# Turned pieces of a 256 MB adjacency matrix loaded from GpSimd instead of SyncE

### Which function is being tuned?

```python
def gnn(x, adj, W):                                   # x is the layer-normed input
    A_hat = adj + jnp.eye(adj.shape[0])
    d = jnp.sum(A_hat, axis=1) ** (-0.5)              # needs all of a row before it can be used
    return jax.nn.relu((d[:, None] * A_hat * d[None, :]) @ (x @ W.T))

x = x + gnn(layernorm(x), adj, W)
x = x + ffn(layernorm(x))                             # slice weights (softmax, 8 heads x 64), mixing, back
```

### What was edited?

All C pieces are loaded by GpSimd, in order among its other work; N pieces stay on SyncE, and both have semaphores of their own. A C piece no longer holds 256 consecutive rows: two pieces of a half block of 512 rows take turns in groups of 32 rows, and a partition holds 8 consecutive rows of a group. The source of one DMA has dimensions 8 (groups of 32 rows, 64 rows apart) x 32 rows x 256 columns; runs are still 1 KB, 256 of them in a DMA, and each partition is still written with 8 KB on end.

```diff
-                    for a in (0, 2, 1, 3):            # SyncE
-                        c0 = p.J * BK + a * WC
-                        src = adj[r0:r0 + PR, c0:c0 + WC].rearrange("(u q) c -> q u c", q=Q)
-                        sp.dma_start(raw[Q * a:Q * (a + 1), p.slot, :].rearrange("q (u c) -> q u c", c=WC), src)\
-                            .then_inc(a_in[p.slot], 16)
+            def load(p):                              # GpSimd
+                if p.prev is not None:
+                    pool.wait_ge(piece_v, p.prev + 1)
+                    if p.prev < n1:
+                        pool.wait_ge(piece_a, p.prev + 1)
+                r0 = p.K * BK + p.h * HB + 32 * p.r
+                for a in (0, 2, 1, 3):
+                    c0 = p.J * BK + a * WC
+                    at = adj[r0:r0 + 1, c0:c0 + WC]
+                    src = bass.AP(at.tensor, at.offset, [[64 * N, 8], [N, 32], [1, WC]])
+                    pool.dma_start(raw[Q * a:Q * (a + 1), p.slot, :], src).then_inc(g_in[p.slot], 16)
...
+            for row in first_plan:
+                for u, pieces in row:
+                    if u:
+                        for p in pieces:
+                            load(p)
+            for _, _, pieces in second_plan[:2]:
+                for p in pieces:
+                    load(p)
...
             for i in range(U2):
...
+                if i + 2 < U2:
+                    for p in second_plan[i + 2][2]:
+                        load(p)
                 if i >= 2:
                     for k in tile_steps[i - 2]:
                         slice_step(k)
```

```diff
-                        wait_step(pe, deg_v, "total", K)
...
-                        pe.matmul(bank_d[:, 0:4 * UP], same_q[:, :, :].rearrange("p a q -> p (a q)"), total[:, :],
-                                  start=True, stop=True).then_inc(deg_t.sem, 1)
+                        wait_step(pe, deg_v, "row1", K)
...
+                        cols = bank_d[:, 0:NW].rearrange("p (m r) -> p m r", r=2)
+                        for r in range(2):
+                            pe.matmul(cols[:, :, r], by_col[:, r, :], mid[:, :], start=(r == 0), stop=False,
+                                      skip_group_check=True)
+                        for t in range(2):
+                            pe.matmul(bank_d[:, 4 * t:4 * t + 4], by_nat[:, t, :], group[:, :], start=False, stop=False,
+                                      skip_group_check=True)
+                        for h in range(2):
+                            pe.matmul(bank_d[:, NW + T4 * h:NW + T4 * (h + 1)], by_row[:, h, :], high[:, :], start=False,
+                                      stop=False, skip_group_check=True)
+                        pe.matmul(bank_d[:, NW:2 * NW], ident[:, :], nsum[:, :], start=False, stop=True,
+                                  skip_group_check=True).then_inc(deg_t.sem, 1)
...
-                    own = bass.AP(at.tensor, at.offset, [list(at.ap[0]), [WC + Q, UP], [1, Q]])
-                    dve.tensor_tensor(own, own, ident[Q * a:Q * (a + 1), Q * a:Q * (a + 1)].unsqueeze(1)
-                                      .to_broadcast([Q, UP, Q]), ALU.add).then_inc(diag_done, 1)
+                    part = slice(2 * Q * p.h, 2 * Q * (p.h + 1))
+                    at = raw[part, p.slot, 32 * p.r:]
+                    for u in range(UP):
+                        own = bass.AP(at.tensor, at.offset + u * (WC + 1), [list(at.ap[0]), [64, 4], [8, 4]])
+                        ins = dve.tensor_tensor(own, own, own_m[part, :, :], ALU.add)
+                    ins.then_inc(diag_done, 1)
...
-                    dve.tensor_tensor(row_st[:, :], acc[(f + 2) % 4][:, :], rows[:, f, :], ALU.add).then_inc(fin_sums, 1)
+                    for to, got, had in zip(natural(row_st[:, :]), streamed(acc[(f + 2) % 4][:, :]), streamed(rows[:, f, :])):
+                        ins = dve.tensor_tensor(to, got, had, ALU.add)
+                    ins.then_inc(fin_sums, 1)
```

More of the change, by code:

```diff
@@ L69, in __init__ @@
     def __init__(self):
-        self.n, self.held, self.count = 0, {}, {}
+        self.n, self.held, self.count = 0, {}, {"N": {}, "C": {}}
     def piece(self, slots, at, kind, K, h, r, J, m):
         slot = at % slots
-        self.count[slot] = self.count.get(slot, 0) + (64 if kind == "C" else 16)
-        p = Piece(self.n, slot, self.held.get(slot), self.count[slot], kind, K, h, r, J, m)
+        count = self.count[kind]
+        count[slot] = count.get(slot, 0) + (64 if kind == "C" else 16)
+        p = Piece(self.n, slot, self.held.get(slot), count[slot], kind, K, h, r, J, m)
         self.held[slot] = self.n
@@ L184, in gnn_slice_ffn @@
         junk = sb("junk", [P, WC])
-        same_q = sb("same_q", [P, AG, Q])
         same_r = sb("same_r", [P, Q])
         group = sb("group", [P, AG])
+        top_e = sb("top_e", [P, 2, 4])
+        mid = sb("mid", [P, 4])
+        mid_by = sb("mid_by", [P, 2, 4])
+        low = sb("low", [P, 2, 4])
+        high = sb("high", [P, 4])
+        own_m = sb("own_m", [P, 4, 4])
         half = sb("half", [P, 1])
@@ L193, in gnn_slice_ffn @@
         csum = sb("csum", [P, 4 * UP])
[L194 to L198, removed]
+        by_col = row_st[:, 0:2 * P].rearrange("p (r m) -> p r m", r=2)
+        by_nat = row_st[:, 2 * P:4 * P].rearrange("p (r m) -> p r m", r=2)
+        by_row = nat[:, 2:4, :]
+        rsq = sb("rsq", [P, 2 * NW])
+        dall = sb("dall", [P, 2 * NW])
+        dsel = dall[:, 0:NW]
         dcol = sb("dcol", [P, TILES])
@@ L221, in gnn_slice_ffn @@
         a_in = [sem(f"a_in{i}") for i in range(SLOTS)]
+        g_in = [sem(f"g_in{i}") for i in range(SLOTS)]
         piece_a = sem("piece_a")
@@ L240, in gnn_slice_ffn @@
         prep_a = Steps(sem("prep_a"), "sqrt")
-        deg_v = Steps(sem("deg_v"), "nsum csum spot total inv dsel scaled dcol")
+        deg_v = Steps(sem("deg_v"), "nsum csum col0 col1 nat0 nat1 row0 row1 inv scaled dcol")
         deg_t = Steps(sem("deg_t"), "sums")
@@ L263, in gnn_slice_ffn @@
         tt_done = sem("tt_done")
-        set_v = Steps(sem("set_v"), "sel same group tmax tinv bx_wide wslT wlog blog_sum blog whi wlo")
+        set_v = Steps(sem("set_v"), "same group top high low half own mid tmax tinv bx_wide wslT wlog blog_sum blog whi wlo")
         set_t = Steps(sem("set_t"), "wslT wlog blog")
@@ L445, in load @@
                     sp.wait_ge(piece_v, p.prev + 1)
-                    if p.prev < n1:
-                        sp.wait_ge(piece_a, p.prev + 1)
+                    sp.wait_ge(piece_a, p.prev + 1)
                 r0 = p.K * BK + p.h * HB + p.r * PR
[L449 to L452, removed]
-                    for a in (0, 2, 1, 3):
-                        c0 = p.J * BK + a * WC
-                        src = adj[r0:r0 + PR, c0:c0 + WC].rearrange("(u q) c -> q u c", q=Q)
-                        sp.dma_start(raw[Q * a:Q * (a + 1), p.slot, :].rearrange("q (u c) -> q u c", c=WC), src)\
-                            .then_inc(a_in[p.slot], 16)
+                src = adj[r0:r0 + PR, p.J * BK:(p.J + 1) * BK].rearrange("(t p) c -> p t c", p=P)
+                sp.dma_start(raw[:, p.slot, :].rearrange("p (t c) -> p t c", c=BK), src).then_inc(a_in[p.slot], 16)
             def load_sw(r):
@@ L488, in _ @@
                 for u, pieces in row:
-                    for p in pieces:
-                        load(p)
+                    if u is None:
+                        load(pieces[0])
                     if u and u.m in load_after:
@@ L494, in _ @@
             load_x(1)
[L495 to L500, removed]
             for g in range(2, FB):
-                if last_unit[g - 2] + 6 >= U2:
-                    load_x(g)
+                load_x(g)
             for r in range(SLOTS2):
@@ L726, in row_sums @@
             def row_sums(p):
-                act.wait_ge(a_in[p.slot], p.landed)
+                act.wait_ge((a_in if p.kind == "N" else g_in)[p.slot], p.landed)
                 if p.n >= 1:
@@ L750, in degree_root @@
                 wait_step(act, deg_t, "sums", K)
-                act.activation(rsq[:, :], bank_d[:, 0:4 * UP], ACT.Sqrt).then_inc(deg_a.sem, 1)
+                act.activation(rsq[:, :], bank_d[:, 0:2 * NW], ACT.Sqrt).then_inc(deg_a.sem, 1)
             def save_sums(K):
@@ L838, in take @@
             def take(p):
-                dve.wait_ge(a_in[p.slot], p.landed)
+                dve.wait_ge((a_in if p.kind == "N" else g_in)[p.slot], p.landed)
                 if p.kind == "N":
@@ L844, in take @@
                 if p.J == p.K:
-                    a = 2 * p.h + p.r
-                    at = raw[Q * a:Q * (a + 1), p.slot, :]
-                    own = bass.AP(at.tensor, at.offset, [list(at.ap[0]), [WC + Q, UP], [1, Q]])
-                    dve.tensor_tensor(own, own, ident[Q * a:Q * (a + 1), Q * a:Q * (a + 1)].unsqueeze(1)
-                                      .to_broadcast([Q, UP, Q]), ALU.add).then_inc(diag_done, 1)
-                    dve.wait_ge(diag_done, 4 * p.K + a + 1)
```

(63 more changed lines are left out.)

### Where does the old version spend its time?

One profiled execution on the slowest core, in us unless ns is written; L12 is line 12 of the kernel. 1 busy time (PEld: TensorE's weight loads), 2 busy tenths in 40 slices (PEclk: granted clock), 3 DMA queues, 4 the chain that ended last, 5 costly groups with the idle time before them and its releaser, 6 DMA issues.

```text
span 1801.6 us, 13606 instructions
## 1 busy us (share of the span) xinstructions
PE 1234.5 (69%) x3074; PEld 579.5 (32%) x3074; DVE 1195.4 (66%) x1603; ACT 659.4 (37%) x2833; POOL 220.8 (12%) x242
## 2 busy tenths in 40 slices
PE   1032254256566657658769767989898989897788
PEld 1010021122223223223324323444444444443444
DVE  5475654654565675677668767787878787776644
ACT  3444343343344444444444430233333333334211
POOL 1000000000000000000000000133333333334212
PEclk9996576677778878879889989999999999999679
DMA  9999999989999999999999999999999999997546
GB/s 323 385 298 361 294 295 263 241 255 241 250 229 241 226 249 240 231 241 231 233 234 237 235 232 223 204 251 250 256 243 252 247 253 248 254 233 164 117 99 158
DMA packets 371504, 437.60 MB, mean 243 GB/s; under 512 B 22728, under 2 KB 335176, under 8 KB 371424
## 3 DMA queue, kind: packets, MB, share of 16 engines
q1 hardware_dynamic: 365408, 417.85, 96.0%
q0 software_dynamic: 6016, 18.90, 3.3%
HBM read 415.69 MB, written 20.97 MB: 242 GB/s over the span
## 4 chain that ended last, share of the span: by engine, by line
PE 36%; DMA 28%; SPq 18%; DVE 14%; issue 4%; POOL 0%; ACT 0%; DVEq 0%; POOLq 0%; ACTq 0%
DMA raw<-in_adj 25%; PE acc L529 25%; SPq L456 16%; DVE turned L835 4%; PE acc L714 3%; PE bank_ab L606 2%; DVE part_n L841 2%; DMA x_in<-in_L_ffn_hy_out_w 1%; DVE part_c L853 1%; SPq L451 1%; DVE mx L1007 1%; PE bank_c L598 1%; DVE raw L1003 1%; PE bank_c L600 1%; PE bank_c L599 1%
## 5 line engine op out<-in xcount | busy, mean ns | idle before, releaser
L529 PE MATMUL acc<-turned,sup 128*128 128x512 f32 x2048 | 976.6, 635 | 181.4 <-DVE turned L835 120.8
L835 DVE STREAM_TRANSPOSE turned<-raw 128x2048 f32<-128x2048 f32 x256 | 583.7, 2297 | 158.3 <-PE acc L529 158.3
L529 PEld LDWEIGHTS acc<-turned,sup 128*128 128x128 f32 x2048 | 415.3, 205 | 719.5 <-issue 512.0
L737 ACT ACTIVATE bank_ab<-raw 128x256 f32<-128x256 f32 x576 | 213.9, 371 | 362.1 <-DMA raw<-in_adj 275.7
L853 DVE TENSOR_REDUCE part_c<-raw 128x3 f32<-128x768 f32 x144 | 136.6, 948 | 144.0 <-DMA raw<-in_adj 142.8
L841 DVE TENSOR_REDUCE part_n<-raw 128x1 f32<-128x1024 f32 x112 | 134.7, 1214 | 146.7 <-DMA raw<-in_adj 146.6
L731 ACT ACTIVATE bank_ab<-raw 128x1024 f32<-128x1024 f32 x112 | 114.9, 1026 | 206.5 <-DMA raw<-in_adj 206.1
L791 ACT ACTIVATE raw<-raw,neg_mx 128x64 f32<-128x64 f32 x512 | 170.1, 337 | 2.6 <-POOL raw L1258 2.5
L784 ACT ACTIVATE xnT<-bank_ab 128x128 fp32r<-128x128 f32 x64 | 17.7, 277 | 410.8 <-PE bank_c L600 361.5
L1244 POOL TENSOR_TENSOR rstd<-mvx,half 128x4 f32<-128x4 f32 x16 | 16.4, 1026 | 1215.3 <-DVE mvx L990 1215.3
L563 PE MATMUL bank_d<-total,same_q 128*128 128x32 f32 x16 | 5.1, 409 | 162.7 <-DVE total L889 162.7
(11 more groups left out here) (208 smaller groups left out, 852.8 us busy)
## 6 DMA issues: line engine op xcount, KB each, us to landing
raw<-in_adj SPq DMA_DIRECT2D x1024, 256.0 KB, 8.2
raw<-in_adj SPq DMA_DIRECT2D x112, 1024.0 KB, 15.0
raw<-sw_dram SPq DMA_DIRECT2D x64, 256.0 KB, 7.1
sw_dram<-raw POOLq DMA_DIRECT2D x56, 256.0 KB, 7.8
sup<-in_x SPq DMA_DIRECT2D x32, 128.0 KB, 4.9
x_in<-in_x SPq DMA_DIRECT2D x16, 256.0 KB, 10.5
out_x<-raw POOLq DMA_DIRECT2D x16, 256.0 KB, 5.0
x_in<-in_L_ffn_hy_in_w SPq DMA_DIRECT2D x9, 256.0 KB, 10.3
```

The costliest lines, as they stand in the source:

```text
L529: ins = pe.matmul(acc[b][:, :], sup[:, u.J * NW + w, :], turned[:, u.m % 2, w, :], start=(u.first and w == 0), stop=(u.last and w == NW - ...
L737: ins = act.activation(junk_of(u), raw[:, p.slot, u * WC:(u + 1) * WC], ACT.Copy, accum_out=part_c[:, p.K % 2, UP * (2 * p.h + p.r) + u, p ...
L835: dve.transpose(turned[:, p.m % 2, :, p.r * PR:(p.r + 1) * PR].rearrange("p w (u q) -> p u w q", q=Q), raw[:, p.slot, :].rearrange("p (u w ...
```

### What were the times without the change?

| what | us |
|---|---|
| median of the timed runs | 1798.57 |
| the profiled execution, its own time | 1803.56 |
| its span in the profile | 1801.6 |
| first reading, about | 0 to 1040 |
| second reading, about | 1040 to 1650 |
| mixing and the way back, about | 1650 to 1801 |

### Did it help?

Run time went down by 7.7%.

The kernel takes 1658.16 us (median of 3 runs, 1656.37 to 1664.05); its ratio to the kernel before is 0.9234, with a 95% interval of 0.9191 to 0.9277. That is 140 us less; 1580 had been predicted, in a range of 1480 to 1695. The execution under the profiler has a span of 1662.1 us, beside 1801.6.

A forecast was written before the change was run, and what follows sets the result against it. The prediction took the DMA engines to bound the first reading and TensorE to leave little in the second. It summed 830 + 595 + 151 us (last stretch unchanged) to about 1576, said 1580 us, range 1480 to 1695.

The forecast's parts named there:

- In the first reading the DMA engines are the limit.: First reading: DMA share 1.02 over 1040 us at 262 GB/s, while VectorE is busy 645 us and TensorE 569 us.
- GpSimd joins runs into packets, so that turned pieces move at 318 GB/s.: First reading: GpSimd's queue joins runs into packets, so 155 MB in 1 KB runs take 487 us, not 753.
- The first reading could fall to 774 us; VectorE and the slots make it 830.: First reading: faster transfers allow 774 us; VectorE work and slot order then show, so 830 us, 210 us less.
- 487 and 287 had been put down: First reading's transfers: 155 MB at 318 GB/s take 487 us, 117 MB of summed-only pieces at 409 GB/s about 287.
- TensorE's 569 us in the whole stretch: First reading: TensorE's busy time, set beside 1040 us in which the DMA engines are the limit.
- The longer diagonal and degree work will show.: First reading, VectorE: longer diagonal and degree work, with the order of slots, lifts 774 us to 830.
- The second reading gains perhaps 15 us.: Second reading: TensorE busy 546 of 610 us leaves little; DMA slack gives perhaps 15 us, so 595 us.
- 8.8 was said: Second reading, GpSimd: 5.6 us of issues plus 3.2 us softmax per unit, 493 us for 56 units, fitting but tight.
- The strongest way to slower: an issue of 1.5 us.: GpSimd issue 1.5 us, not 0.7: second reading 851 us, first gains only 170, about 1870 us; slower chance 0.09.

### Why was the prediction right on the side, and 78 us too fast?

The main cause of the 140 us is the outer dimension of 8 in the source of the DMAs, on GpSimd's queue: with the turned pieces issued by GpSimd, an outer dimension of 32 gave 1768.59 us and one of 8 gave 1650.45, beside 1798 before. The prediction had the place right, but not the reason. By its reason alone, the queue, the kernel would have stayed at 1768.59 us, outside the range of 1480 to 1695; that 1658.16 lies in it is owed to a dimension that the prediction did not look at, and is luck.

Its 78 us lie in two stretches: 210 us were to be gained in the first reading and 155.7 were; 15 in the second, and 16.4 were lost. That is 86 us too much; the rest is rounding and the base, a span of 1801 us beside a median of 1798.57. (The prediction cut the first reading at 1040 us; by the mark used here it ended at 1072.8, so gains are compared and not ends.)

**"In the first reading the DMA engines are the limit."** Right. Their share was 1.02 of 1073 us, and the whole gain, 155.7 us, came there: the stretch ended at 917.1 us.

**"GpSimd joins runs into packets, so that turned pieces move at 318 GB/s."** This step failed. That the queue joins them was right: packets per DMA fell from 272 to 80 when GpSimd alone was put in place, with the old outer dimension of 32. But the rate where nearly only turned pieces are loaded rose from 236 to 247 GB/s only, the first reading fell to 1017.8 us, and the time to 1768.59 us. The 318 GB/s came from stores of 128 partitions, and was taken as a property of the queue; in loads of 32 partitions the same queue gave 245 GB/s of its share with an outer dimension of 32, and 295 with one of 8, near the 318 by another cause.

What the other 100 us of the first reading came from is shown by two pairs of kernels that differ in that dimension, in different orders of rows. With GpSimd's issue, the rows of a partition 32 apart and all other work as before, an outer dimension of 8 in place of 32 gave 1650.45 us in place of 1768.59, with a first reading of 901.3 us. With the rows of a partition close together, the changed kernel took 1658.16 us with 8 and 1779.76 with 16. So the order of the rows in a partition gives nothing by itself; from SyncE, with an outer dimension of 32, it left the time at 1797.84 beside 1798.03 us.

What 8 changes can be seen from SyncE's queue with the same source. The engines' share fell from full to 55%, the packets fell from 272 to 264 per DMA (256 runs and 16 packets of 4 bytes, then 256 and 8), and 192 GB/s still passed, 24 GB/s for each of 8 engines where 16 had given 14.8 each. In the records of the traces 8 or 9 packets are under way most of the time, where it had been 16 or more, and a packet of 1 KB takes 46.4 ns where it took 76.6. So a DMA of this form runs on 8 engines, and each of them does more. From SyncE half of the engines stay idle, and the time rose to 2026.14 us; from GpSimd the share is full (0.98 of the first reading), so both halves work. There a packet of 4 KB takes 271 ns on average with an outer dimension of 32 and 223 with one of 8, near the ends of the two first readings. The Trainium skill, page "DMA: Bandwidth & Descriptors", section "Why a DMA increments its semaphore by 16 and not by 1", has it so: a copy is split over the largest number of engines up to 16 that divides the slowest dimension of both sides, SyncE's queue always taking the lowest-numbered ones and GpSimd's the next ones in turn. The shares of 55% and 98% agree with it.

Why an engine among 8 moves more than one among 16 is not settled. Either form writes 32 partitions; with 8 engines each writes 4 partitions and with 16 each writes 2. The Trainium skill, page "DMA: Bandwidth & Descriptors", section "The descriptor swizzle", says that in a transfer to 128 partitions each engine writes two groups of 4 neighbouring partitions that lie behind one port of SBUF. If that holds here, 16 engines on 32 partitions share 8 ports in pairs; this is a guess, for no run took the ports apart from the number of engines.

**"The first reading could fall to 774 us; VectorE and the slots make it 830."** It gained 155.7 us where 210 had been put down. Two terms were mis-sized. Over the first reading the turned pieces moved at 288 GB/s of their queue's share (155.75 MB in 58.9% of 917 us), not 318, and the summed pieces, with 9 MB of other loads, at 357 (126.53 MB in 38.6%), not 409, once both kinds were in flight: 540 and 354 us, 894 together, where 487 and 287 had been put down. The other is TensorE: in the last two of the eight block rows it is busy 102 of 114 and 115 of 127 us, and 76% of the chain that ended last there are its products. These lines of that chain (start us, length us) are of the kernel after, 676 to 917 us:

```profile
677.80 85.41 PE acc L523 x192
...
791.51 98.61 PE acc L523 x224
```

The prediction compared the DMA time with TensorE's 569 us in the whole stretch; but they are not spread evenly: after the change 218 of its 568 us lie in the last 241 of 917 us, where a block row has the most pieces to multiply.

**"The longer diagonal and degree work will show."** It did, a little: with the same outer dimension of 8 but the old order and work, the time was 7.7 us shorter (1650.45 beside 1658.16 us). The first reading was 15.8 us shorter (901.3 beside 917.1), but in profiled executions that were 19 us apart, so the medians tell more; and the rows lie elsewhere in memory too, so not all of it need be that work.

**"The second reading gains perhaps 15 us."** It lost 16.4 (569.0 to 585.4 us). The issue time was well sized, 0.72 us where 0.7 was put down, so a unit took 9.0 us of GpSimd where 8.8 was said. What failed was to ask whether this fits the average stretch: units of the second reading come every 8.5 us while TensorE runs through (its products begin at 1180.88, 1189.41 and 1197.95 us), and 9.0 us is more. ScalarE then waited 133.9 us for GpSimd's weights. VectorE's subtract-and-scale grew from 346 to 608 ns, and with SyncE loading the second reading again it was 345 ns; from 917 us on the 48 that overlap a DMA issue of GpSimd take 675 ns on average, the 16 others 333 to 347. The Trainium skill, page "SBUF — State Buffer", section "Who interferes with whom", says that such an operation can take a port pair that GpSimd shares, and that the later of the two waits; the growth agrees. With the second reading alone given back to SyncE, its DMA engines full at 1.05, it took 568.0 us and the kernel 1643.90 us, 14 us less than the changed kernel. With GpSimd's issue in the old form it took 588.4 us, so the cost belongs to the queue and not to the form.

The chain that ended last in the second reading adds a third candidate. ScalarE is not among its 195 longest pieces; GpSimd's issues of turned pieces hold 4.2% of it and the transfers 3.8%, together about 47 of 586 us; with SyncE loading the second reading neither is among the 195 longest. They stand there at three places, each time behind a reciprocal root that GpSimd computes in order with its issues; its waits for VectorE before these roots sum to 55.5 us. One of the three (start us, length us):

```profile
1456.37 1.03 POOL rstd L1307
1457.40 0.74 POOL raw L1275
1458.14 2.13 POOL raw L1275 x3
...
1471.32 7.37 DMA raw<-in_adj
```

How the 16 us divide between late loads, late weights and the slower VectorE was not taken apart.

**"The strongest way to slower: an issue of 1.5 us."** It did not come: an issue took 717 ns on average, and 586 ns with an outer dimension of 32 or 16.

### What carries over to other kernels?

Where DMAs fill a part of the partitions and the DMA engines are full, try the outer dimension of the access pattern and the issuing queue together: here GpSimd's queue alone gave 1.5%, the outer dimension of 8 on SyncE's queue made the kernel 13% slower, and both together gave 8%. Take a transfer rate only from rows with the same direction, partitions and runs as the transfer it is to price. Before work goes to an idle engine, sum its work per unit in the stretch where it is not idle, and compare that with the pace of the engine that leads there.

### What was not expected of the hardware?

Packets that are fewer and larger were not faster here: 80 packets a DMA gave 247 GB/s, and 144 gave a time 118 us shorter. The 64 more packets are all under 512 B (88264 such packets in the changed kernel, 22728 before, 65536 more for 1024 DMAs); the trace has them as 65536 packets of 16 bytes, of which the kernel before has none, and what they carry is not shown by any run. Half of the DMA engines moved 192 GB/s in 1 KB runs, four fifths of what all 16 had moved in the kernel before.
